# States written in place, int8 levels, smaller reloads and maxima, and the first attention rows on VectorE

### What does this kernel compute?

```python
# 64 steps over t, for 128 batches and 256 channels (a)
gate = sigmoid(h @ Wh.T + z_t @ Wz.T + b)
h = tanh(h * (1 - alpha) + gate * z_t)          # every h is kept: hs
# feed-forward with fake quantization to int8 levels; I = 704 (b)
def act_fake_quant(x, clip_factor):
    scale = sigmoid(clip_factor) * max(abs(x)) / 127
    return clip(round(x / scale), -128, 127) * scale
xq = act_fake_quant(hs, clip_x)
hidden = silu(xq @ quant(w_gate).T) * (xq @ quant(w_up).T)
x = x + act_fake_quant(hidden, clip_down) @ quant(w_down).T
# attention block with hyperbolic layers, an MLP and an MX-quantized product (c)
x = x + mx_ffn(dit_block(x, cond))
```

### What does the change do?

1. Recurrence: tanh writes each state straight into `hs`, and all readers take it from there; the first state is read from `condt`. The ring, its two first copies and its sixteen DMA copies are gone.
2. Rounding in stages 2 and 3: ScalarE writes int8 levels (scaling, rounding and clipping in one activation), and one copy turns int8 into bf16. In stage 2 that copy is on GpSimd (VectorE for the first two groups), where two GpSimd operations stood. In stage 3 there are three activations to int8 and three copies a group (ScalarE, GpSimd and VectorE one each); before, there were five activations, one clip on GpSimd and three passes on VectorE.
3. Maxima in stage 2: three a group over pairs of tiles, in other places of VectorE's order, for two over three tiles each.
4. Stage 3: the six reloads of 1536 KB become 18 pieces spread over nine groups; loads are issued ahead of stores; the output has three buffers for two and VectorE writes into it directly; the MLP's weight products are spread over 16 groups; its bias sum is made on VectorE and ends in one matmul, for eight matmuls before.
5. Attention: the first group's normalization and its shift move from GpSimd to VectorE.

```diff
 # recurrence
+        def state(t, c):
+            return k["hs"][:, t // H, c, t % H * P:(t % H + 1) * P]
-                for c in range(C):
-                    sp.wait_ge(h_ready[c], (n + 1) * H + 1)
-                sp.dma_start(k["hs"][:, n:n + 1, :, :].rearrange("p g c r -> p (g c r)"),
-                             hring[:, :, half * H:(half + 1) * H, :].rearrange("p c t b -> p c (t b)")).then_inc(h_stored[half], 16)
...
-            for half in range(2):
-                sp.wait_ge(h_stored[half], 16 * (T // U))
...
-                    nc.scalar.activation(hring[:, c, t % U, :], total[:, c, :], ACT.Tanh).then_inc(h_ready[c], 1)
+                    nc.scalar.activation(state(t, c), total[:, c, :], ACT.Tanh).then_inc(h_ready[c], 1)
 # hidden
-                pool.wait_ge(rounded_ready, g + 1)
-                pool.tensor_scalar(rounded[:, g % 2, :, :], rounded[:, g % 2, :, :], ROUND + QMAX, ROUND - QMAX - 1.0,
-                                   ALU.min, ALU.max).then_inc(clipped, 1)
-                pool.wait_ge(clipped, g + 1 - EARLY)
+                pool.wait_ge(levels_ready, g + 1)
                 if g >= 3:
                     pool.wait_ge(prod_ready, (g - 2) * IC)
-                pool.tensor_scalar(xq[:, g % 3, :, :], rounded[:, g % 2, :, :], 1.0, -ROUND, ALU.mult, ALU.add).then_inc(xq_ready, 1)
+                pool.tensor_copy(xq[:, g % 3, :, :], levels[:, g % 2, :, :]).then_inc(xq_ready, 1)
...
-                nc.scalar.activation(rounded[:, g % 2, :, :], k["hs"][:, g, :, :], ACT.Copy,
-                                     bias=ROUND, scale=k["xinv"][:, 0:1]).then_inc(rounded_ready, 1)
+                nc.scalar.activation(levels[:, g % 2, :, :], k["hs"][:, g, :, :], ACT.Copy, scale=k["xinv"][:, 0:1]).then_inc(levels_ready, 1)
...
+                nc.vector.tensor_reduce(out=part[:, 3 * g + q:3 * g + q + 1], in_=place[g][:, 2 * q:2 * q + 2, :],
                                         axis=AX.XY, op=ALU.max, apply_absolute_value=True).then_inc(group_max, 1)
...
-                    if j == 2 and g >= 1:
-                        half_max(g - 1, 1)
-                    if j == 3:
-                        half_max(g, 0)
+                    if j == 0 and g >= 1:
+                        pair_max(g - 1, 2)
+                    if j in (2, 3):
+                        pair_max(g, j - 2)
 # ffn
-        scaled = m.sb("scaled", [P, 2, 2, D])
-        xout = m.sb("xout", [P, 2, GT, D])
+        xout = m.sb("xout", [P, 3, GT, D])
...
+        RELOAD = (0, 0, 0, 1, 1, 1, 2, 3, 3, 4, 5, 5, 6, 6, 7, 7, 8, 8)
         NQ = IC // 2
+        LEVELS = (2, 1, 0)
+        JORDER = (4, 5, 2, 3, 0, 1)
...
+        def whole_pair(n, q):
+            return place[order[n]][:, 2 * q, 0:GR // 2].bitcast(I8).rearrange("p (j r) -> p j r", j=2)
...
-                if n < len(SPILLED):
-                    sp.wait_ge(whole_ready, 2 * (n + 1))
-                    sp.wait_ge(cut_ready, n + 1)
-                    sp.dma_start(place[SPILLED[n]], k["hid_dram"][n]).then_inc(hid_loaded[n], 16)
+                if n >= 1 and n + 1 < NG:
+                    load(n + 1)
+                for piece, turn in enumerate(RELOAD):
+                    if turn == n:
+                        r, q = piece // NQ, LEVELS[piece % NQ]
...
+                        sp.dma_start(place[SPILLED[r]][:, 2 * q:2 * q + 2, :], k["hid_dram"][r][:, 2 * q:2 * q + 2, :]).then_inc(hid_loaded[r], 16)
...
-                if 2 <= n < FC + 2:
-                    turn_f1(n - 2)
-                if 4 <= n < FC + 4:
-                    multiply_f1(n - 4)
+                if n % 2 == 0:
+                    turn_f1(n // 2)
+                else:
+                    multiply_f1(n // 2)
...
-                nc.scalar.activation(pair(n, q), pair(n, q), ACT.Copy, bias=ROUND, scale=k["hinv"][:, 0:1]).then_inc(level_ready, 1)
+                nc.scalar.activation(whole_pair(n, q), pair(n, q), ACT.Copy, scale=k["hinv"][:, 0:1]).then_inc(level_ready, 1)
...
+                nc.scalar.activation(hq[:, n % 2, 0:2, :], whole_pair(n, 0), ACT.Copy).then_inc(act_whole, 1)
...
+                pool.tensor_copy(hq[:, n % 2, 4:6, :], whole_pair(n, 2)).then_inc(pool_whole, 1)
...
+                nc.vector.tensor_copy(hq[:, n % 2, 2:4, :], whole_pair(n, 1)).then_inc(dve_whole, 1)
...
-                nc.vector.tensor_scalar(hq[:, n % 2, 4:6, :], place[order[n]][:, 4:6, :], ROUND + QMAX, ROUND,
-                                        ALU.min, ALU.subtract).then_inc(cut_ready, 1)
...
 # attention
-            norm(0)
-            shift(0)
             clip_u(0)
...
+            dve.wait_ge(s["ln_x"], 1)
+            dve.wait_ge(s["xf_loaded"], 16)
+            for j in range(GT):
+                nc.vector.tensor_scalar(u[:, j, :], xf[:, j, :], ln_of(0, j, 0), ln_of(0, j, 1), ALU.mult, ALU.add).then_inc(s["xhat_ready"], 1)
             modulate(0)
+            dve.wait_ge(s["um_ready"], 1)
+            dve.wait_ge(s["sh_loaded"], 32)
+            nc.vector.tensor_tensor(u[:, :, :], u[:, :, :], shb[:, :, :], ALU.add).then_inc(s["u_ready"], 1)
```

More of the change, by code:

```diff
@@ L28 @@
 I32 = mybir.dt.int32
+I8 = mybir.dt.int8
 F8 = mybir.dt.float8e4
@@ L207, in recurrence, with state_in, wait_state @@
         TURN_MX = 58
+        def state(t, c):
+            return k["hs"][:, t // H, c, t % H * P:(t % H + 1) * P]
+        def state_in(t, c):
+            return state(t - 1, c) if t else k["condt"][:, c, :]
+        def wait_state(eng, t, c):
+            if t:
+                eng.wait_ge(h_ready[c], t)
+            else:
+                eng.wait_ge(condt_ready, 1)
         @block.sync
@@ L277, in recur @@
                 for kc in range(C):
-                    pe.wait_ge(h_ready[kc], t + 1)
+                    wait_state(pe, t, kc)
                     for c in range(C):
                         last = nc.tensor.matmul(gsum[t % 2][c][:, 0:P], k["w0t"][:, kc, c * P:(c + 1) * P],
-                                                hring[:, kc, (t + U - 1) % U, :], start=False, stop=(kc == C - 1))
+                                                state_in(t, kc), start=False, stop=(kc == C - 1))
                         if kc == C - 1:
@@ L775, in everywhere, with scale_weights @@
                 c.do(nc.vector.tensor_reduce(out=col[:, 1:2], in_=pg[0][:, 0:P], axis=AX.X, op=ALU.max))
+            def scale_weights():
+                c.do(nc.vector.tensor_scalar(k["wxscale"][:, :], k["wscale"][:, :], k["xscale"][:, 0:1], None, ALU.mult))
+                for v in range(2):
+                    nc.vector.memset(k["wxscale"][INNER - (IC - 1) * P:P, (v + 1) * IC - 1:(v + 1) * IC], 0.0).then_inc(wx_ready, 1)
             everywhere(0, k["rmax"][:, :])
@@ L781, in _, with pair_max @@
             nc.vector.reciprocal(k["xinv"][:, :], k["xscale"][:, :]).then_inc(scale_ready, 1)
-            c.do(nc.vector.tensor_scalar(k["wxscale"][:, :], k["wscale"][:, :], k["xscale"][:, 0:1], None, ALU.mult))
-            for v in range(2):
-                nc.vector.memset(k["wxscale"][INNER - (IC - 1) * P:P, (v + 1) * IC - 1:(v + 1) * IC], 0.0).then_inc(wx_ready, 1)
             for g in range(EARLY):
-                dve.wait_ge(rounded_ready, g + 1)
-                nc.vector.tensor_scalar(rounded[:, g % 2, :, :], rounded[:, g % 2, :, :], ROUND + QMAX, ROUND - QMAX - 1.0,
-                                        ALU.min, ALU.max).then_inc(clipped_first, 1)
+                dve.wait_ge(levels_ready, g + 1)
+                nc.vector.tensor_copy(xq[:, g, :, :], levels[:, g, :, :]).then_inc(xq_ready, 1)
+                if g == 0:
+                    scale_weights()
             dve.wait_ge(wx_ready, 2)
[L792 to L798, removed]
+            def pair_max(g, q):
+                hidden_done(dve, g * IC + 2 * q)
+                hidden_done(dve, g * IC + 2 * q + 1)
+                nc.vector.tensor_reduce(out=part[:, 3 * g + q:3 * g + q + 1], in_=place[g][:, 2 * q:2 * q + 2, :],
                                         axis=AX.XY, op=ALU.max, apply_absolute_value=True).then_inc(group_max, 1)
@@ L850, in ffn @@
         bsq = m.sb("bsq", [P, 1])
+        bsum = m.sb("bsum", [P, 2 * D])
         pmt = m.ps("pmt", [P, 512])
@@ L864, in ffn @@
         level_ready = m.sem("level_ready")
[L865 to L869, removed]
+        act_whole = m.sem("act_whole")
+        dve_whole = m.sem("dve_whole")
+        pool_whole = m.sem("pool_whole")
         down_ready = m.sem("down_ready")
@@ L876, in ffn @@
         mv_kept = m.sem("mv_kept")
-        x_stored = [m.sem(f"x_stored{i}") for i in range(2)]
+        x_stored = [m.sem(f"x_stored{i}") for i in range(3)]
         block = ctx.enter_context(nc.Block())
@@ L884, in ffn, with pair @@
             place[g] = place[freed[n]]
+        RELOAD = (0, 0, 0, 1, 1, 1, 2, 3, 3, 4, 5, 5, 6, 6, 7, 7, 8, 8)
         NQ = IC // 2
+        LEVELS = (2, 1, 0)
+        JORDER = (4, 5, 2, 3, 0, 1)
+        def pair(n, q):
+            return place[order[n]][:, 2 * q:2 * q + 2, :]
```

(111 more changed lines are left out.)

105 lines of the change are left out of this document (26 added, 79 removed).

### What did one profiled run look like?

One profiled execution on the slowest core, in us unless ns is written; L12 is line 12 of the kernel. 1 busy time (PEld: TensorE's weight loads), 2 busy tenths in 40 slices (PEclk: granted clock), 3 DMA queues, 4 the chain that ended last, 5 costly groups with the idle time before them and its releaser, 6 DMA issues.

```text
span 1234.2 us, 21063 instructions
## 1 busy us (share of the span) xinstructions
PE 1064.8 (86%) x6272; PEld 751.3 (61%) x6294; DVE 992.4 (80%) x2362; ACT 889.9 (72%) x2338; POOL 641.3 (52%) x1074
## 2 busy tenths in 40 slices
PE   8999967774899279999999999999978689988885
PEld 7888843331444147777777777777766245555544
DVE  6888758887868557888888888888876799989984
ACT  3545458886987246888888888888857888888872
POOL 2344316553567433555555555555331376666764
PEclk9999979998899589999999999999977889989998
DMA  7334320351987534444434443443343556666733
GB/s 245 117 108 90 121 94 6 124 205 50 341 278 221 150 85 100 107 106 108 114 103 104 103 103 104 110 107 75 86 91 80 103 104 156 157 150 169 171 103 119
DMA packets 116290, 156.37 MB, mean 127 GB/s; under 512 B 9296, under 2 KB 99536, under 8 KB 114640
## 3 DMA queue, kind: packets, MB, share of 16 engines
q1 hardware_dynamic: 115632, 155.03, 45.7%
q10 hardware_dynamic: 544, 0.00, 0.0%
HBM read 111.22 MB, written 27.00 MB: 112 GB/s over the span
## 4 chain that ended last, share of the span: by engine, by line
PE 39%; DVE 9%; ACT 9%; issue 5%; POOL 3%; DMA 1%; SPq 0%; POOLq 0%; ACTq 0%; DVEq 0%
PE t_bk L2044 8%; PE t_fB L2058 7%; PE t_fA L2058 6%; PE t_bk L1396 4%; PE t_fB L2121 4%; PE t_bk L2031 3%; PE t_fB L1417 2%; PE t_bk L2100 2%; DVE t_o L2392 2%; DVE t_hsum L2376 1%; DVE t_y L2372 1%; ACT t_vbd L1461 1%; PE t_fB L2092 1%; ACT t_vbd L1477 1%; ACT t_junk L1435 1%
## 5 line engine op out<-in xcount | busy, mean ns | idle before, releaser
L1396 PE MATMUL t_bk<-k_w12g,t_ut 128*128 128x512 f32 x256 | 124.2, 608 | 2.4 <-ACT t_ut L1517 1.2
L412 POOL TENSOR_SCALAR s_hleak<-s_hring,k_leak 128x128 f32<-128x128 f32 x128 | 47.6, 372 | 100.5 <-ACT s_hring L367 93.5
L2058 PE MATMUL t_fA<-k_wqkv,t_ut 128*128 128x512 f32 (+1 forms) x256 | 91.3, 500 | 1.2 <-ACT t_ut L2157 1.2
L2058 PE MATMUL t_fB<-k_wqkv,t_ut 128*128 128x512 f32 (+1 forms) x256 | 90.9, 498 | 0.0
L1973 POOL TENSOR_TENSOR t_qk<-t_y,t_fac 128x512 f32<-128x512 f32 x64 | 67.6, 1087 | 40.1 <-DVE t_fac L2450 40.1
L280 PE MATMUL s_gsum<-s_hring,k_w0t 128*128 128x128 f32 x512 | 77.8, 295 | 7.9 <-ACT s_hring L367 3.3
L1396 PEld LDWEIGHTS t_bk<-k_w12g,t_ut 128*128 128x128 f32 x256 | 49.8, 195 | 52.9 <-issue 48.4
L757 ACT ACTIVATE a_silu<-a_pg,k_wxscale 128x512 f32<-128x512 f32 x96 | 64.5, 687 | 23.8 <-PE a_pu L715 22.1
L2031 PE MATMUL t_bk<-t_qbd,t_kpar 64*128 64x128 f32 x1024 | 77.1, 292 | 4.6 <-ACT t_qt L2180 2.3
L715 PE MATMUL a_pg<-a_xq,k_wgt 128*128 128x512 bf16 x185 | 57.3, 389 | 27.5 <-DVE k_own L809 13.8
L2392 DVE TENSOR_TENSOR t_o<-t_bk,t_rden 64x128 f32<-64x128 f32 x256 | 74.0, 289 | 8.4
(11 more groups left out here) (382 smaller groups left out, 3180.9 us busy)
## 6 DMA issues: line engine op xcount, KB each, us to landing
t_scb<-g_rows SPq DMA_DIRECT2D x64, 256.0 KB, 4.7
t_shb<-g_rows SPq DMA_DIRECT2D x64, 256.0 KB, 5.5
hidden_rows<-k_own SPq DMA_DIRECT2D x6, 1536.0 KB, 5.4
s_xrow<-in_x_dram SPq DMA_DIRECT2D x16, 512.0 KB, 3.6
k_hs<-s_hring SPq DMA_DIRECT2D x16, 512.0 KB, 3.1
b_xin<-in_x_dram SPq DMA_DIRECT2D x16, 512.0 KB, 4.6
x_rows<-b_xout SPq DMA_DIRECT2D x16, 512.0 KB, 5.2
t_xf<-x_rows SPq DMA_DIRECT2D x16, 512.0 KB, 4.0
```

What stands on the lines that cost most here:

```text
L1396: last = nc.tensor.matmul(z.fW[:, j, :], z.ut[:, c, j * P:(j + 1) * P], k["w12g"][:, c, :], start=False, stop=(c == C - 1))
L2058: last = nc.tensor.matmul(dst[:, w0:w1], ut[:, c, j * P:(j + 1) * P], k["wqkv"][:, c, w0:w1], start=(c == 0), stop=(c == C - 1))
```

### How fast was the old version?

| what | us |
|---|---|
| median of three runs | 1240.65 (1235.1 to 1241.93) |
| the profiled execution: its own time | 1236.04 |
| its span | 1234.2 |
| recurrence, until its last tanh | 0 to 168.4 |
| first feed-forward product, first to last silu | 179.2 to 296.0 |
| second one, first rounding to last row statistics | 303.3 to 406.5 |
| first TensorE work of attention | 425.3 |
| TensorE busy | 1064.8 (86%) |
| VectorE busy | 992.4 (80%) |
| ScalarE busy | 889.9 (72%) |
| GpSimd busy | 641.3 (52%) |

### What did the forecast say?

The prediction saw a four-engine chain in the recurrence, TensorE waiting for VectorE in the first feed-forward, and DMA left bounding the second. Savings of 3, 5, 9 and 11 us sum to 28: 1212 us, 8 in 10 between 1200 and 1225.

### Faster or slower?

Change in run time: -2.5%.

The changed kernel takes 1206.47 us (median of four runs, 1204.05 to 1212.15), where the kernel before, run beside it, took 1238.28 us: a ratio of 0.9749, with a 95% interval of 0.9699 to 0.9798. The span of the profiled execution went from 1234.2 to 1202.2 us.

| stretch | before, us | after, us | difference |
|---|---|---|---|
| start to the end of the last tanh | 168.35 | 169.53 | +1.2 |
| last tanh to ScalarE's first operation of the next stage | 3.66 | 1.35 | -2.3 |
| from there to the first silu | 7.23 | 5.97 | -1.3 |
| first feed-forward, first silu to the end of the last | 116.80 | 108.18 | -8.6 |
| to the first rounding of the second feed-forward | 7.26 | 6.18 | -1.1 |

What follows compares the result with a forecast made beforehand.

Steps and rivals of the forecast that it cites:

- its largest term: Second feed-forward: four ScalarE activations a group for five and three output buffers take about 103 us to 92, 11 saved.
- slack from waits: Second feed-forward, after its first part: ScalarE (42.1 of 50.0 us) and DMA (0.75) idle from waits between loads, stores and buffers.
- DMA as the bound that is left: Second feed-forward after the change: DMA limits it, some 28 MB at 354 GB/s being 80 us, 92 with filling and draining.
- shorter maxima in better places: First feed-forward: three maxima of two thirds the length block TensorE less; half its 18.6 us wait, 9 us, saved.
- the shorter tail: First feed-forward: a shorter tail, counted within the 9 us saved there, with no size of its own.
- The recurrence: Behind the last tanh, ScalarE's 3.67 us gap shrinks without the last state copy; with two start copies gone, 3 us saved.
- The two small copies at the start: Start of the recurrence: two small copies go too, counted within the 3 us saved there.
- The start of attention: Between row constants (416.2 us) and TensorE's start (425.3): scaling, multiplying and adding take about 4 us on VectorE, 5 saved.
- The rival, slow int8 conversions: Slow int8 conversions on VectorE and GpSimd add 1 us to each of 32 groups: 1245 us; slower overall given 0.03.

### Why was the prediction right, and where its reasons were not?

The forecast was 1212 us (1200 to 1225), and the kernel takes 1206.5. The sum held because the steps erred in both directions. That its largest term came near is partly luck: its reason left out a part of the change that the gain needs.

- **The main cause: the second feed-forward, 103.2 to 88.6 us, 14.6 of the 32 us of the span.** Forecast were 11, by one ScalarE pass less a group and by three output buffers, with the DMA engines as the bound that is left. A third limit was overlooked: TensorE. Read as slack from waits was a window in which TensorE was busy 48.3 of 50.0 us, because the MLP's weight products and bias matmuls sat in eight consecutive groups and made seven of them 6.3 to 6.9 us long (the eighth, of 10.0 us, holds a wait and a stretch of lower clock too). The change spreads the products over all 16 groups and takes the bias off TensorE, which brings a group to 4.4 us.

  Taken out of the whole change, the spread products, with the bias sum, cost 10.3 us (98.9), and the third buffer with its direct write 12.2 us (100.8), each most of the gain; an extra ScalarE pass a group cost 5.5 us (94.1). None of the parts gives much alone: int8 rounding alone left the stage at 103.9 us (the kernel at 0.9990 of its time), the spread products alone at 101.4, the new queue with three buffers alone at 98.9. So the parts' shares overlap and do not add up.

  With fp32 rounding ScalarE has 81 to 82 us of work between first and last rounding, and that stretch took 87 us or more in three runs, in each of which TensorE's long groups or the two buffers were still there. With int8 and the extra pass the same work fitted into 83.6 us; with int8 as in the change it is 68 us, in a stretch of 73.6.
- **DMA as the bound that is left: wrong as the one bound.** With the six whole reloads of 1536 KB put back into the first six groups the stage lost 3.1 us, less than by the other parts taken out of it. Nor were 354 GB/s, from which the forecast took 80 us of transfer, a ceiling: from 307 to 347 us the changed kernel moved 373 GB/s, with the DMA engines' share at 1.00. In those 40 us TensorE had no gap either (40.0 us busy), and ScalarE was busy 36.2: TensorE and the DMA engines are both full there.
- **The first feed-forward: right.** Forecast were 9 us from shorter maxima in better places, with the shorter tail; measured are 8.6 and 1.1. The maxima over pairs as the only change of that stage took it from 116.8 to 108.2 us; the old maxima in the changed kernel took it back to 115.9. TensorE's waits for VectorE moved with them: 18.6 us before, 13.5 after, 23.0 with the old maxima put back. All idle time ahead of the same matmuls was 27.5, 17.0 and 26.5 us, which is nearer to the gain.
- **The recurrence: the mechanism right, the size a little off.** Forecast were 3 us, measured 2.3: the gap behind the last tanh fell from 3.7 to 1.4 us. The two small copies at the start gave nothing that shows: the last tanh ended between 168.1 and 170.1 us in eleven traces, with either recurrence.
- **The start of attention: 5 us forecast, 2.9 measured between constants and TensorE.** The step that failed is that scaling, multiplying and adding would take about 4 us on VectorE. They took 6, since the first of the four small passes took 2.478 us beside GpSimd's memset instead of 0.411. With the memsets held back until the rows were done, the passes took 1.38 us in sum and the forecast time was there: 4.1 us.
- **Not forecast:** 1.3 us ahead of the first silu, where the first two groups are rounded with two passes less on ScalarE. This goes with the first feed-forward's int8 rounding: the stretch took 5.8 to 6.0 us in all seven traces that have it, and 7.2 in the four that do not.
- **Not explained:** 2.3 us in the unchanged rest. It took 806.2 to 813.6 us in eleven traces, so the 2.3 us are not put down to the change.

The rival, slow int8 conversions, did not come about: a copy from int8 to bf16 of 128x1024 took VectorE 0.68 to 1.44 us, GpSimd 1.03 to 1.56 us and ScalarE 1.06 us; the fp32 passes of that size had taken 0.68 to 1.73, 1.04 to 1.37 and 1.04 to 1.06 us.

What stays open: no run had the whole change with fp32 rounding alone put back, so the share of int8 is seen only through the extra ScalarE pass, which put back the pass but not the clips on the other engines. The third buffer was tried only together with VectorE's direct write, and the spread of the products only together with the bias sum's move to VectorE. At the start of the stage TensorE ran at its lower clock in both kernels; no run tried to change that.

### What carries over to other kernels?

A stage in which several engines are 80 to 95% busy can have several limits one behind the other: here parts that gave 0 to 4 us alone were worth 10 to 12 in company, so parts are to be judged by taking each out of the whole, not only by adding it. Look for side work that sits in consecutive groups of a steady loop; spread evenly it can use the time that the other groups leave. Before work is moved to VectorE, look at what GpSimd does at that moment, a memset included.

### What was not expected of the hardware?

- A VectorE pass of 128x256 fp32 took 2.478 us beside a GpSimd memset, and 0.411 us without it.
- int8 as the target of a ScalarE activation cost no more than fp32 here: 1.135 us for 128x1024, 1.136 before.
- With the same 28.3 MB to move, the DMA engines' share was 0.80 of 103.2 us before and 0.89 of 88.6 us after: a share of 0.80 left room for a stage 14.6 us shorter, and 0.89 alone does not say that they held it.
